# First layer of a graph network: one-hots of 32 steps in one VectorE instruction, and a block's sums, transposes and scans half a group later

**Trace summary.** One profiled execution on the slowest core, in us unless ns is written; L12 is line 12 of the kernel. 1 busy time (PEld: TensorE's weight loads), 2 busy tenths in 40 slices (PEclk: granted clock), 3 DMA queues, 4 the chain that ended last, 5 costly groups with the idle time before them and its releaser, 6 DMA issues. The chain is left out here.

```text
span 8494.0 us, 167853 instructions
## 1 busy us (share of the span) xinstructions
PE 6670.2 (79%) x47814; PEld 4768.9 (56%) x47814; DVE 5291.6 (62%) x9996; ACT 1854.0 (22%) x4749; POOL 5785.0 (68%) x5797
## 2 busy tenths in 40 slices
PE   3788867787778739888888688888887788888884
PEld 3677745555555526666666455555554455555553
DVE  9999976666666655555555465555555555555554
ACT  0577723333333300000000211111111211111110
POOL 2222267777777767777777677777777777777777
PEclk7899979999999969999999899898988889999987
DMA  5400035555555524444444343343333443333333
GB/s 187 167 16 16 14 95 151 150 154 151 152 153 149 145 62 125 126 121 120 121 120 122 110 116 108 107 108 108 108 108 99 130 107 107 108 107 107 107 107 80
DMA packets 780743, 966.07 MB, mean 114 GB/s; under 512 B 353587, under 2 KB 391347, under 8 KB 777780
## 3 DMA queue, kind: packets, MB, share of 16 engines
q1 hardware_dynamic: 480870, 558.48, 21.6%
q0 software_dynamic: 185600, 197.76, 12.9%
q10 hardware_dynamic: 114198, 208.88, 6.5%
HBM read 595.28 MB, written 369.25 MB: 114 GB/s over the span
## 5 line engine op out<-in xcount | busy, mean ns | idle before, releaser
L893 POOL DMA_INDIRECT gat<-typed_table,idx x2738 | 2658.6, 971 | 893.8 <-issue 729.0
L893 POOL DMA_INDIRECT gat<-node_table,idx x2640 | 2606.5, 987 | 840.5 <-issue 753.4
L1937 PE MATMUL ps<-big 128*128 128x320 bf16 x14700 | 2279.8, 307 | 168.5 <-DVE big L1402 116.4
L1937 PE MATMUL ps<-shared,big 128*128 128x320 bf16 x11760 | 1897.5, 325 | 54.9 <-DMA big<-node_masks 54.9
L1937 PEld LDWEIGHTS ps<-big 128*128 128x128 bf16 x14700 | 1459.2, 101 | 767.0 <-DVE big L1402 146.3
L1937 PEld LDWEIGHTS ps<-shared,big 128*128 128x128 bf16 x11760 | 1247.9, 106 | 623.8 <-issue 55.2
L2001 PE MATMUL ps<-ident,gat 128*128 128x128 f32 x3136 | 644.4, 289 | 972.2 <-DVE gat L1503 719.4
L991 ACT COPY dmp<-ps 128x256 f32<-128x256 f32 x1568 | 579.8, 370 | 2939.3 <-PE ps L1955 2920.6
L2001 PEld LDWEIGHTS ps<-ident,gat 128*128 128x128 f32 x3136 | 385.3, 145 | 1337.6 <-issue 1318.9
L1498 DVE COPY idx<-srct_i 128x4 int32 (+1 forms) x784 | 148.6, 190 | 1291.5 <-DMA gat<-typed_table,idx 1276.3
L1415 DVE SCALAR_TENSOR_TENSOR picked_nodes<-node_ids,nodes_in_groups,ps 128x320 f32<-128x320 f32 x882 | 478.4, 542 | 693.6 <-PE ps L1937 427.9
(11 more groups left out here) (314 smaller groups left out, 7300.3 us busy)
## 6 DMA issues: line engine op xcount, KB each, us to landing
scan_rows<-dmp ACTq DMA_DIRECT2D x784, 256.0 KB
big<-node_masks SPq DMA_DIRECT2D x588, 320.0 KB
flags<-keep_and_type_rows SPq DMA_DIRECT2D x784, 128.0 KB
node_masks<-big SPq DMA_DIRECT2D x196, 320.0 KB
spread_table<-tsl SPq DMA_DIRECT2D x101, 576.0 KB
shared<-spread_table SPq DMA_DIRECT2D x196, 288.0 KB
gat<-typed_table,idx POOLq DMA_INDIRECT x2738
gat<-node_table,idx POOLq DMA_INDIRECT x2640
```

Source lines behind the costliest of these rows:

```text
L893: nc.gpsimd.indirect_dma_start(gat[:, k, g // ST, g % ST, :], None, table[:, :], bass.IndirectOffsetOnAxis(ap=idx[:, k, g:g + 1], axis=0)) ...
L1937: last = nc.tensor.matmul(product_bank(q, n), by[:, tile_of(q, n), a, :], rows[:, t, a, :, :].rearrange("p d b -> p (d b)"), start=a == 0 ...
```

**Old kernel.**

- median of three runs: 8494.15 us (8487.0 to 8499.41)
- the profiled execution: 8496.42 us, span 8494.0 us
- loop of the first layer's steps: first one-hots at 253.8 us, last at 1057.1 us
- one group in it: 21.2 us (transposes of keys at 600.46 and at 621.69 us)
- busy in 600 to 800 us: PE 175.22, DVE 187.06, ACT 144.99, POOL 41.41 us
- granted TensorE clock in 400 to 1000 us: 1.00

**Task.**

```
h = jnp.maximum(_layernorm(x, axis=-1), 0.0)
x = x + _L0_gnn_ref(h, src, dst, ...)
...
out_deg = segment_sum(ones, edge_src, N); in_deg = segment_sum(ones, edge_dst, N)
norm = rsqrt(out_deg[edge_src] * in_deg[edge_dst])
msg = x[edge_src] * norm[:, None]
agg = segment_sum(msg, edge_dst, N)
h = gelu(agg @ w1 + b1, approximate=False)
out = h @ w2 + b2
```

**Change tried.** One-hots are made for two batches by one instruction, so there are two buffers of 32 steps in place of four of 16. Buffers move: the second pair of tiles lies in `ws` and in a tile that later holds flags, group rows and picks. `scan_block` and `sum_terms` on VectorE move to n = 0 and 4 and take blocks one half-group older; `turn_sums` on TensorE moves from n = 3 to n = 1, ahead of `end_block`; `turn_scans`, the copies and the scatters follow half a group later. The loop peels a third group.

```diff
             def group_of_steps(g, live, more):
-                for n in range(8):
-                    h, b = n // 4, n % AHEAD
+                for n in range(0, 8, 2):
+                    h, b = n // 4, n // 2 % 2
                     if n % 4 == 0:
                         dve.wait_ge(s_key, 2 * g + h + 1)
-                    if live(1) or n >= AHEAD:
-                        dve.wait_ge(s_stb, 32 * g + 4 * (n + 1 - AHEAD))
-                    for to, ids, f in ((oh4[b], iota_hi[:, :, :], 0),
...
-                        last = onehots(to, ids, keys[:, f, n * HB:n * HB + HB])
-                    last.then_inc(s_soh, 1)
-                    if n == 1 and more(1):
+                    if live(1) or n >= 4:
+                        dve.wait_ge(s_stb, 32 * g + 4 * n - 8)
+                    for to, ids, f in ((oh2[b], iota_hi[:, :, :], 0),
...
+                        last = onehots(to, ids, keys[:, f, n * HB:(n + 2) * HB])
+                    last.then_inc(s_soh, 2)
+                    if n == 0 and more(1):
                         mask_sources(g + 1)
-                    if n % 4 == 2 and live(1):
-                        scan_block(2 * g + h - 2, h, is_at(g, 1) and h == 0, live(2))
-                    if n % 4 == 3 and (live(1) or h):
-                        sum_terms(2 * g + h - 1, 1 - h, live(2) or live(1) and h)
+                    if n % 4 == 0 and (live(2) or live(1) and h):
+                        scan_block(2 * g + h - 3, 1 - h, is_at(g, 1), live(3) or live(2) and h)
+                    if n % 4 == 0 and live(1):
+                        sum_terms(2 * g + h - 2, h, live(2))
...
                     if n == 1 and more(1):
                         turn_keys(g + 1, True)
                     if n % 4 == 0 and (live(1) or h):
                         begin_block(2 * g + h - 1, 1 - h, live(2) or live(1) and h)
+                    if n % 4 == 1 and live(1):
+                        turn_sums(2 * g + h - 2, h)
                     if n % 4 == 1 and (live(1) or h):
                         end_block(2 * g + h - 1, 1 - h)
-                    if n % 4 == 2 and live(1):
-                        turn_scans(2 * g + h - 2, h, live(2) or h)
-                    if n % 4 == 3 and (live(1) or h):
-                        turn_sums(2 * g + h - 1, 1 - h)
+                    if n % 4 == 2 and (live(2) or live(1) and h):
+                        turn_scans(2 * g + h - 3, 1 - h, live(2))
...
-                    if n % 4 == 3 and live(1):
-                        keep_slot_rows(2 * g + h - 2, h, g - 1 if live(2) else None)
+                    if n % 4 == 3 and (live(2) or live(1) and h):
+                        keep_slot_rows(2 * g + h - 3, 1 - h, g - 2 + h if live(3) or live(2) and h else None)
```

More of the change, by code:

```diff
@@ L70 @@
 SLOTS = TP * WN
-AHEAD = 4
 JB = 5
@@ L180, in gnn_kernel @@
         node_id = sb("node_ids", [P, JB])
-        grows = sb("group_rows", [P, K, P], f16)
-        picked = sb("picked_nodes", [P, D, JB])
         ident = sb("ident", [P, P])
@@ L212, in gnn_kernel @@
         gat = sb("gat", [P, K, GH, ST, D])
-        flags = sb("flags", [P, 2, KD, SH], bf16)
+        late = sb("flags_group_rows_and_picks", [P, HB * CW])
+        cut_f, cut_g = KD * SH, KD * SH + K * P // 2
+        flags = late[:, 0:cut_f].bitcast(bf16).rearrange("p (r k n) -> p r k n", r=2, k=KD)
+        grows = late[:, cut_f:cut_g].bitcast(f16).rearrange("p (k e) -> p k e", k=K)
+        picked = late[:, cut_g:cut_g + D * JB].rearrange("p (d b) -> p d b", d=D)
         keep8 = flags[:, :, :, :].rearrange("p r k n -> p (r k) n")
@@ L229, in gnn_kernel, with doubled @@
         ol = sb("ol", [P, 2, HB // HQ, CW, HQ], f16)
[L231 to L239, removed]
+        def doubled(a, w):
+            return a.bitcast(f16).rearrange("p (q w i) -> p q w i", q=2 * HB // HQ, w=w)
+        oh2 = [oh[:, :, :, :, :].rearrange("p b q w i -> p (b q) w i"),
+               doubled(ws[:, :, :].rearrange("p j d -> p (j d)")[:, 0:HB * P], P)]
+        ol2 = [ol[:, :, :, :, :].rearrange("p b q w i -> p (b q) w i"), doubled(late[:, :], CW)]
         fst = sb("first_targets", [CP, CK])
@@ L515, in unit @@
                 body(g, lambda m: not isinstance(g, int) or g >= m, lambda m: not isinstance(g, int) or g + m < NGRP)
-            for g in range(2):
+            for g in range(3):
                 unit(g)
-            with eng.Fori(2, NGRP - 2) as g:
+            with eng.Fori(3, NGRP - 2) as g:
                 unit(g)
@@ L868, in _ @@
                 gather_chunks(x)
+                if x > 3:
+                    scatter_slots(2 * x - 7)
                 if x >= 3:
                     scatter_slots(2 * x - 6)
-                    scatter_slots(2 * x - 5)
-            for b in range(2 * NGRP - 6, 2 * NGRP):
+            for b in range(2 * NGRP - 7, 2 * NGRP):
                 scatter_slots(b)
@@ L1052, in group_of_steps @@
                         keep_keys(g + 1, 0, True)
-                    if n % 4 == 3 and live(1):
-                        keep_slot_rows(2 * g + h - 2, h, g - 1 if live(2) else None)
+                    if n % 4 == 3 and (live(2) or live(1) and h):
+                        keep_slot_rows(2 * g + h - 3, 1 - h, g - 2 + h if live(3) or live(2) and h else None)
             def last_slot_rows():
-                for h in range(2):
-                    keep_slot_rows(2 * NGRP + h - 2, h, NGRP - 1)
+                for b in range(2 * NGRP - 3, 2 * NGRP):
+                    keep_slot_rows(b, b % 2, b // 2)
             dense(act, group_of_steps, last_slot_rows)
@@ L1193, in onehots @@
             def onehots(to, ids, vals):
-                n, w = vals.shape[0], ids.shape[1]
-                return v.tensor_tensor(to, ids.unsqueeze(1).to_broadcast([n, HB // HQ, w, HQ]),
-                                       vals.rearrange("p (q i) -> p q i", i=HQ).unsqueeze(2).to_broadcast([n, HB // HQ, w, HQ]),
+                n, w, q = vals.shape[0], ids.shape[1], vals.shape[1] // HQ
+                return v.tensor_tensor(to, ids.unsqueeze(1).to_broadcast([n, q, w, HQ]),
+                                       vals.rearrange("p (q i) -> p q i", i=HQ).unsqueeze(2).to_broadcast([n, q, w, HQ]),
                                        ALU.is_equal)
@@ L1353, in group_of_steps @@
             def group_of_steps(g, live, more):
-                for n in range(8):
-                    h, b = n // 4, n % AHEAD
+                for n in range(0, 8, 2):
+                    h, b = n // 4, n // 2 % 2
                     if n % 4 == 0:
                         dve.wait_ge(s_key, 2 * g + h + 1)
-                    if live(1) or n >= AHEAD:
-                        dve.wait_ge(s_stb, 32 * g + 4 * (n + 1 - AHEAD))
-                    for to, ids, f in ((oh4[b], iota_hi[:, :, :], 0),
-                                       (ol4[b][:, :, 0:J * WN, :], iota_r[:, 0:J * WN, :], 1),
-                                       (ol4[b][:, :, J * WN:CW, :], iota_r[:, J * WN:CW, :], 2)):
-                        last = onehots(to, ids, keys[:, f, n * HB:n * HB + HB])
-                    last.then_inc(s_soh, 1)
-                    if n == 1 and more(1):
+                    if live(1) or n >= 4:
+                        dve.wait_ge(s_stb, 32 * g + 4 * n - 8)
+                    for to, ids, f in ((oh2[b], iota_hi[:, :, :], 0),
+                                       (ol2[b][:, :, 0:J * WN, :], iota_r[:, 0:J * WN, :], 1),
+                                       (ol2[b][:, :, J * WN:CW, :], iota_r[:, J * WN:CW, :], 2)):
+                        last = onehots(to, ids, keys[:, f, n * HB:(n + 2) * HB])
+                    last.then_inc(s_soh, 2)
+                    if n == 0 and more(1):
                         mask_sources(g + 1)
-                    if n % 4 == 2 and live(1):
-                        scan_block(2 * g + h - 2, h, is_at(g, 1) and h == 0, live(2))
-                    if n % 4 == 3 and (live(1) or h):
-                        sum_terms(2 * g + h - 1, 1 - h, live(2) or live(1) and h)
+                    if n % 4 == 0 and (live(2) or live(1) and h):
+                        scan_block(2 * g + h - 3, 1 - h, is_at(g, 1), live(3) or live(2) and h)
+                    if n % 4 == 0 and live(1):
+                        sum_terms(2 * g + h - 2, h, live(2))
             def last_blocks():
+                scan_block(2 * NGRP - 3, 1, False, True)
+                sum_terms(2 * NGRP - 2, 0, True)
+                sum_terms(2 * NGRP - 1, 1, True)
                 scan_block(2 * NGRP - 2, 0, False, True)
-                sum_terms(2 * NGRP - 1, 1, True)
                 scan_block(2 * NGRP - 1, 1, False, True)
@@ L1815, in group_of_steps @@
                 for n in range(8):
-                    h, b = n // 4, n % AHEAD
+                    h, b, q = n // 4, n // 2 % 2, n % 2 * HB // HQ
                     pe.wait_ge(s_soh, 8 * g + n + 1)
@@ L1821, in group_of_steps @@
                         for c in range(4 * r, 4 * r + 4):
```

(16 more changed lines are left out.)

**Estimate beforehand.** The first layer's loop was taken to turn on TensorE and ScalarE, not VectorE. Adding 0.5 and 0.1 us a group, 0.6 us x 38 = 23 us less a little, plus 1 to 2 us of trail, gave 8516 us, range 8485 to 8540.

**After the run.** The edit cost 0.51% of the run time.

The changed kernel takes 8540.77 us (median of four runs, 8530.19 to 8547.92) against 8494.54 us (four runs, 8487.0 to 8499.41): the ratio is 1.0051, 95% interval 1.0035 to 1.0067, slower by about 46 us. The profiled executions stand at spans of 8528.3 and 8494.0 us, 34 us apart. What the first layer costs is better seen in them: the first store of the node table that closes it starts at 1152.7 us after and at 1108.9 us before, 43.8 us later. The layers behind it are the same code, and in this pair of executions they gave back some 9 us, less than the 12 us by which the runs of before differ among themselves.

What follows compares the result with a forecast made beforehand.

Steps and rivals of the forecast that it cites:

- VectorE is the busiest engine of the loop but doesn't pace it: First layer's step loop: VectorE is busiest, idling 1.29 us per group for TensorE, but the loop turns on TensorE and ScalarE.
- The wait for a pair made from late keys, 0.5 us a group: Group's first batch: waits for a whole pair of one-hots, so the block's products start about 617.5 instead of 617.05 us.
- The scan behind the pair also delays the block's products: Start of the block's products: also waits for the scan standing behind that pair; no size of its own.
- The transpose of sums, out of a wait that hid it, 0.1 us in one half: TensorE's transpose (0.27 us, hidden before) moves ahead of the block's end, costing about 0.1 us in the group's other half.
- Together 0.6 us x 38 = 23 us: First layer's 38 groups: the two lengthened steps together add 0.6 us each, 23 us, less a little.
- A longer trail of steps, 1 to 2 us: After the first layer's loop: the later trail of steps adds 1 to 2 us.
- The later layers stay as they are: Layers after the first: no change in time.
- The strongest other way, 72 us faster if VectorE set the pace: First layer's loop: 1.29 us idle and 0.6 us starts come free, about 8422 us; faster by over 0.2% given 0.18.
- 0.6 us of saved starts a group: VectorE in the first layer's loop: the saving in instruction starts per group that the faster case counted.
- the forecast's own 0.2 us a pair: VectorE's one-hots: three instruction starts saved per pair of batches, some 0.2 us of about 4.5.

**Why the prediction was right in direction and short in size.**

The main cause of the slower kernel: a group's first products need a whole 32-step pair of one-hots (4.36 us), which can only start once ScalarE has copied the group's keys. TensorE stands still for 1.19 us before each group's first batch, and in 12 of 38 groups its clock then falls to half. With nothing but the copy of the keys moved earlier, the kernel took 8502.79 us (1.0014 of before) instead of 8540.77 (1.0051), and the clock stayed at 1.00.

- *VectorE is the busiest engine of the loop but doesn't pace it.* Right. Its wait of 1.29 us per group for the block's end vanished and its instructions became fewer, and the group still grew from 21.23 to 21.86 us. Before the change, in a group of 21.23 us, TensorE was busy for 18.6 us and ScalarE for 15.5; they paced it by waiting for each other, and VectorE's 19.9 us ran beside that chain.
- *The wait for a pair made from late keys, 0.5 us a group.* Right in place, and 0.42 us in size: from the batch ahead of the wait to the batch behind the block's products TensorE needs 6.86 us instead of 6.44, and a group of 21.86 us falls to 21.44 with the keys copied early. The pair was put at 4.4 us and took 4.36.
- *The scan behind the pair also delays the block's products.* The prediction named it beside the pair. In the changed kernel it isn't what is waited for: with the scan moved ahead of the keys the time stayed at 8539.6 us. With one-hots of 16 steps again it was: a group took 21.90 us with the scan behind two batches, and 21.44 with the scan ahead of the keys.
- *The transpose of sums, out of a wait that hid it, 0.1 us in one half.* It costs that in both halves, so this term was half of what it should have been. From one batch to the next across the block's end TensorE needs 5.34 us instead of 5.23 in one half and 3.22 instead of 3.12 in the other, 0.21 us a group, which is what the run with early keys was left with (21.44 less 21.23). No run moved this transpose alone, so its cost is read from the rows and not shown by a run.
- *Together 0.6 us x 38 = 23 us.* This sum is the step that failed, not by its rate (0.63 us measured) but by what it left out: it took every group at the full granted clock that the loop had before. Twelve groups lost another 1.62 us each to a halved clock, 19.4 us. With throwaway transposes filling the gap and all else the same, the kernel took 8520.32 us (1.0033 of before) and the clock stayed at 1.00; the forecast of 8516 us (1.0026) is about this kernel's time. The measured 8540.77 us lie 0.8 us above the range's upper end of 8540.
- *A longer trail of steps, 1 to 2 us.* A little short: from the start of the last one-hots to the node table's first store it is 54.4 us after and 51.8 before, 2.6 us more.
- *The later layers stay as they are.* No lasting difference shows beyond the spread of the runs; the first layer's 43.8 us nearly make up the 46 us of the medians.
- *The strongest other way, 72 us faster if VectorE set the pace.* It didn't come about: with the stall taken away, so that VectorE's savings could show, the kernel was still at 1.0014 of before. (Its 0.6 us of saved starts a group doesn't fit the forecast's own 0.2 us a pair either: four pairs make 0.8, and a pair was measured at 4.36 us where its two batches took 4.57.)

On the clock, the Trainium skill, "TensorE: Matmul & The Clock Gate", section "A second HAM failure mode: psum-queue depth-cycling", tells of a kernel whose TensorE idles briefly between groups of matmuls, often enough that its clock swings between the two levels. This trace agrees: evictions from PSUM leave 0.23 us gaps between quarters of a batch, the new wait adds 1.19 us, and the rows behind it show a granted clock of 0.50. Without the new wait, before the change, the same 0.23 us gaps left the clock at 1.00.

**What to carry to other kernels.**

Doubling the work of one instruction saves its start (here some 0.2 us of 4.6 a pair, on an engine that had time to spare) and nearly doubles the time from its input to its first result (from 2.33 to 4.36 us); look for the input that comes last, and ask whether a consumer was already waiting there. If the larger instruction is wanted, move its late input forward, as one line did here. And price a new gap on TensorE twice: for the gap, and for the work right behind it, which may run at half the clock. Here the second price was 19.4 us, nearly as much as the first, though it fell due in 12 of 38 groups only.

**What the runs showed of the hardware that was not expected.**

Behind a gap of 1.19 us, which followed a microsecond or two of matmuls broken by waits, the granted clock fell to 0.50 for about 3 us in 12 of 38 groups. A gap of 1.57 us in the same loop, which followed matmuls without a break, never had this effect in the stretch of 400 to 1000 us. The other groups of that stretch had the same gap of 1.19 us and kept 1.00. The groups that are hit come regularly, every fourth or fifth one, alone or two in a row; why these stays open. Filling the gap with nine idle transposes ended it: more instructions and 20 us less.
